# Another order of the first loads, busy-work matmuls in TensorE's early waits, and an early Sqrt table

**Profile.** One profiled execution on the slowest core, in us unless ns is written; L12 is line 12 of the kernel. 1 busy time (PEld: TensorE's weight loads), 2 busy tenths in 40 slices (PEclk: granted clock), 3 DMA queues, 4 the chain that ended last, 5 costly groups with the idle time before them and its releaser, 6 DMA issues.

```text
span 643.3 us, 8884 instructions; the slowest of 8 cores (633.9 to 643.3 us)
## 1 busy us (share of the span) xinstructions
PE 608.0 (95%) x3251; PEld 516.1 (80%) x3251; DVE 443.1 (69%) x613; ACT 385.6 (60%) x598; POOL 144.3 (22%) x151
## 2 busy tenths in 40 slices
PE   2899999999999999999999999999989888899996
PEld 1688999888887787888878788887768687899985
DVE  2874223543358887888888888876776879776775
ACT  2353222222268998989899898898720245754761
POOL 4410000000030033113303201020554049234015
PEclk9999999999999999999999999999998898789999
DMA  8336999443269484484677357000450061032002
GB/s 220 129 96 217 269 290 258 147 164 124 105 172 251 72 185 111 85 190 98 119 163 174 84 114 180 18 18 18 101 183 1 0 194 40 15 100 88 2 0 99
DMA packets 73954, 78.70 MB, mean 122 GB/s; under 512 B 34548, under 2 KB 56852, under 8 KB 73784
## 3 DMA queue, kind: packets, MB, share of 16 engines
q1 hardware_dynamic: 72040, 72.71, 42.7%
q0 software_dynamic: 1872, 5.43, 3.2%
HBM read 51.83 MB, written 26.29 MB: 121 GB/s over the span
## 4 chain that ended last, share of the span: by engine, by line
PE 85%; DVE 7%; DMA 3%; issue 2%; ACT 1%; POOLq 0%; POOL 0%; SPq 0%; DVEq 0%; ACTq 0%
PE a_ps L544 15%; PE a_ps L547 8%; PE a_ps_m L190 7%; PE a_ps L230 7%; PE a_ps L664 7%; PE a_ps L231 7%; PE a_ps L665 7%; PE a_ps L666 7%; PE f_ps_b L1203 4%; PE f_ps_i L1222 4%; PE f_ps_f L1167 3%; PE f_ps_a L1185 3%; PE p_ps L1002 3%; DMA o_raw<-in_x 2%; PE a_ps_m L199 1%
## 5 line engine op out<-in xcount | busy, mean ns | idle before, releaser
L219 DVE TENSOR_REDUCE a_mx<-a_ps_m 128x1 fp32r<-128x1024 f32 x96 | 117.4, 1223 | 35.8 <-PE a_ps_m L190 35.8
L258 DVE TENSOR_TENSOR a_pl<-x,xt 128x1024 fp32r<-128x1024 f32 x96 | 117.3, 1222 | 13.3 <-ACT xt L249 13.2
L241 ACT ACTIVATE x<-a_ps 128x1024 f32<-128x1024 f32 x96 | 97.9, 1020 | 19.3 <-PE a_ps L231 17.1
L249 ACT ACTIVATE xt<-x 128x1024 fp32r<-128x1024 f32 x96 | 101.7, 1060 | 2.8
L544 PE MATMUL a_ps<-vd,xt 128*128 128x512 f32 x288 | 89.6, 393 | 0.4 <-POOL rb L351 0.3
L230 PE MATMUL a_ps<-a_q,a_k 128*128 128x512 f32 x192 | 76.0, 396 | 0.0
L664 PE MATMUL a_ps<-xt,vd 128*128 128x512 f32 x192 | 75.7, 394 | 0.2 <-ACT x L277 0.2
L231 PE MATMUL a_ps<-a_q,a_k 128*128 128x512 f32 x192 | 75.7, 394 | 0.0
L665 PE MATMUL a_ps<-a_pl,vd 128*128 128x512 f32 x192 | 75.5, 393 | 0.0
L666 PE MATMUL a_ps<-xt,vd 128*128 128x512 f32 x192 | 75.3, 392 | 0.0
L544 PEld LDWEIGHTS a_ps<-vd,xt 128*128 128x128 f32 x288 | 54.3, 190 | 12.1 <-issue 0.6
(11 more groups left out here) (171 smaller groups left out, 1089.9 us busy)
## 6 DMA issues: line engine op xcount, KB each, us to landing
qk_scr<-x SPq DMA_DIRECT2D x24, 512.0 KB, 3.0
a_q<-qk_scr SPq DMA_DIRECT2D x36, 256.0 KB, 6.6
a_k<-qk_scr SPq DMA_DIRECT2D x36, 256.0 KB, 7.4
wp<-in_L_conv_w_qkv SPq DMA_DIRECT2D x9, 768.0 KB, 7.6
v_scr<-x SPq DMA_DIRECT2D x24, 256.0 KB, 4.9
vd<-v_scr SPq DMA_DIRECT2D x12, 512.0 KB, 9.2
w_scr<-xt POOLq DMA_DIRECT2D x8, 509.2 KB, 6.9
o_raw<-in_x SPq DMA_DIRECT2D x6, 512.0 KB, 11.8
```

Of the source, the lines that this page charges most:

```text
L219: dve.reduce_max(att.mx[:, r, c:c + 1], att.ps_m[:, :], axis=AX.X).then_inc(att.max_read, 1)
L241: act.activation(att.prob[:, s % RP, :], att.ps_s[:, s % RS, :], ACT.Exp, scale=1 / math.sqrt(D)).then_inc(att.exp_done, 1)
L249: act.activation(att.ph[:, s % RP, :], att.prob[:, s % RP, :], ACT.Copy).then_inc(att.hi_done, 1)
L258: dve.tensor_tensor(att.pl[:, w, :], att.prob[:, w, :], f(att.ph[:, w, :]), ALU.subtract).then_inc(att.lo_done, 1)
```

**Timings so far.**

| what | value |
|---|---|
| time, median of 3 runs (lowest to highest) | 644.11 us (644.09 to 645.94) |
| the profiled execution: time, span of its slowest core | 645.12 us, 643.3 us |
| spans of the 8 cores | 633.9 to 643.3 us |
| mean granted TensorE clock of the cores | 0.983 to 0.997 |
| busy, TensorE matmul | 608.0 us, 95% of the span |
| busy, VectorE | 443.1 us, 69% |
| busy, ScalarE | 385.6 us, 60% |
| busy, GpSimd | 144.3 us, 22% |
| first real product matmul (L544) starts | 22.26 us |
| product resumes with tile 3 | 35.03 us |

**Reference program.**

```python
def _gn(v, G=32, eps=1e-5):                    # no weights
    g = v.reshape(B_, G, C_ // G, H_, W_)
    return ((g - mean(g)) / sqrt(var(g) + eps)).reshape(v.shape)

# x is (8, 768, 32, 32) float32; 12 heads of 64
t = _gn(x) as (B, 1024, 768)
qkv = t @ w_qkv + b_qkv                        # w_qkv (768, 2304)
attn = softmax(q @ k^T * 64 ** -0.5)
x = x + (attn @ v) @ w_proj + b_proj           # layer 0
# layer 1: x + irfft2(two complex 8-block layers with a mask between, of rfft2(_gn(x)))
```

**Change tried.** The x tiles and the first weight chunk are loaded in another order: four x tiles, the first half of the chunk (its rows for tiles 0 to 2), two x tiles, the second half, and then the second chunk. The fourth tile's first half gets its `bn_stats` between the first aggregation and `vector_3`, the second half later, and VectorE's work on group 0 and on the statistics of tiles 3 to 5 is interleaved differently. ScalarE begins with a Sqrt of a few numbers ahead of its first Copy, whose result goes to a buffer that is overwritten, and splits the second half of the chunk just before piece (1, 1). TensorE runs 16 busy-work matmuls ahead of group 0's first sum, 4 ahead of its second and 8 behind it, in place of 8 behind the second only. Group 1's sums stand before pieces 5 and 6 of the product in place of 3 and 4.

```diff
--- before.py
+++ after.py
@@ -299,7 +299,7 @@
 
     LEAD_AT = [ITEMS - LEAD - 4 + s + (3 if s >= NT else 0) for s in range(LEAD)]
     TURN_AT = LEAD_AT[NT - 1] + 2
-    WARM = 8
+    WARM = (16, 4, 8)
     SCORES_AT = (ITEMS - 2, ITEMS - 1)
     with ExitStack() as ctx:
         sb = lambda n, s, d=F32: ctx.enter_context(nc.sbuf_tensor(n, s, d))
@@ -321,8 +321,9 @@
         ps_same = ps[:, 0:2, :].rearrange("p b n -> p (b n)")[:, 0:len(SAME_PAIRS) * P]
         x_loaded = [sem(f"q_x_loaded{t}") for t in range(CT)]
         w_loaded = [sem(f"q_w_loaded{r}") for r in range(2)]
+        w_first = [sem(f"q_w_first{k}") for k in range(2)]
         same_set, const_loaded, bias_loaded = sem("q_same_set"), sem("q_const_loaded"), sem("q_bias_loaded")
-        member_loaded, member_set, same_mm = sem("q_member_loaded"), sem("q_member_set"), sem("q_same_mm")
+        member_loaded, member_set, same_mm, sqrt_set = sem("q_member_loaded"), sem("q_member_set"), sem("q_same_mm"), sem("q_sqrt_set")
         bn_done, agg_done = sem("q_bn_done"), sem("q_agg_done")
         wh_done, wl_done = sem("q_wh_done"), sem("q_wl_done")
         norm_done, xh_done, xl_done = [sem(f"q_norm_done{h}") for h in range(2)], sem("q_xh_done"), [sem(f"q_xl_done{k}") for k in range(2)]
@@ -358,6 +359,11 @@
             eng.tensor_scalar(xs[:, t, hs], xs[:, t, hs], mean[:, t:t + 1], rstd[:, t:t + 1],
                               ALU.subtract, ALU.mult).then_inc(norm_done[h], 1)
 
+        def load_first(eng, k):
+
+            ts = slice(k * QT, (k + 1) * QT)
+            eng.dma_start(wst[:, 0, ts, :], w_qkv[k * QC:(k + 1) * QC, columns(0)].rearrange("(t p) n -> p t n", p=P)).then_inc(w_first[k], 16)
+
         def load_w(eng, ci):
             eng.dma_start(wst[:, ci % 2, :, :], w_qkv[:, columns(ci)].rearrange("(t p) n -> p t n", p=P)).then_inc(w_loaded[ci % 2], 16)
 
@@ -365,9 +371,10 @@
         def _(sp):
             sp.dma_start(member, member_in).then_inc(member_loaded, 16)
             for t in range(CT):
-                if t == QT:
-                    load_w(sp, 0)
+                if t == QT + 1:
+                    load_first(sp, 0)
                 sp.dma_start(xs[:, t, :], x[t * P:(t + 1) * P, :]).then_inc(x_loaded[t], 16)
+            load_first(sp, 1)
             load_w(sp, 1)
             for s, (ci, a, m) in enumerate(items):
                 kind, part = CHUNKS[ci]
@@ -417,21 +424,27 @@
             for q, n in ((att.shift_set, HB), (att.exp_done, ST), (att.hi_done, ST)):
                 act.sem_inc(q, n)
 
-            def split_weights(ci):
-                act.wait_ge(w_loaded[ci % 2], 16 * (ci // 2 + 1))
+            def split_weights(ci, parts=(0, 1)):
+                if ci:
+                    act.wait_ge(w_loaded[ci % 2], 16 * ((ci + 1) // 2))
                 if ci >= 2:
                     act.wait_ge(mm_done, starts[ci - 1])
-                for k in range(2):
+                for k in parts:
                     ts = slice(k * QT, (k + 1) * QT)
+                    if ci == 0:
+                        act.wait_ge(w_first[k], 16)
                     act.activation(wh[:, 1 - ci % 2, ts, :], wst[:, ci % 2, ts, :], ACT.Copy).then_inc(wh_done, 1)
 
             act.wait_ge(member_loaded, 16)
+            act.activation(small[0:GROUPS, 1, 0, :], member[:, 0:QT], ACT.Sqrt).then_inc(sqrt_set, 1)
             act.activation(member_r, member, ACT.Copy).then_inc(member_set, 1)
             act.wait_ge(same_mm, 1)
             act.activation(same[:, :, :], ps_same.rearrange("p (i n) -> p i n", n=P), ACT.Copy).then_inc(same_set, 1)
-            split_weights(0)
+            split_weights(0, (0,))
             groups[0].scalar_6(act)
             for h, t in X_ORDER:
+                if (h, t) == (1, 1):
+                    split_weights(0, (1,))
                 if (h, t) == (0, QT):
                     groups[1].scalar_6(act)
                 act.wait_ge(norm_done[h], t + 1)
@@ -471,9 +484,9 @@
                     dve.wait_ge(wh_done, 2 * ci + k + 1)
                     dve.tensor_tensor(wl[:, 1 - ci % 2, ts, :], wst[:, ci % 2, ts, :], f(wh[:, 1 - ci % 2, ts, :]), ALU.subtract).then_inc(wl_done, 1)
 
-            def stats(t):
+            def stats(t, halves=(0, 1)):
                 dve.wait_ge(x_loaded[t], 16)
-                for h in range(2):
+                for h in halves:
                     dve.bn_stats(bn[:, t, h, :], xs[:, t, h * HALF:(h + 1) * HALF]).then_inc(bn_done, 1)
 
             def aggregate(k):
@@ -486,21 +499,24 @@
             for t in range(QT):
                 stats(t)
             aggregate(0)
+            stats(QT, (0,))
             groups[0].vector_3(dve)
             split_weights(0, (0,))
-            stats(QT)
             groups[0].vector_5(dve)
             groups[0].vector_7(dve)
-            for t in range(QT):
-                norm(dve, 0, t)
+            norm(dve, 0, 0)
+            norm(dve, 0, 1)
             rest(dve, 0, 0, 0)
+            norm(dve, 0, 2)
+            stats(QT, (1,))
+            norm(dve, 1, 0)
             stats(QT + 1)
+            norm(dve, 1, 1)
+            norm(dve, 1, 2)
             stats(QT + 2)
             aggregate(1)
-            for t in range(QT):
-                norm(dve, 1, t)
+            groups[1].vector_3(dve)
             split_weights(0, (1,))
-            groups[1].vector_3(dve)
             groups[1].vector_5(dve)
             groups[1].vector_7(dve)
             for h in range(2):
@@ -552,20 +568,25 @@
                 k = int((h, t) in POOL_RESTS)
                 pe.wait_ge(xl_done[k], (VECTOR_RESTS, POOL_RESTS)[k].index((h, t)) + 1)
 
+            def warm(count):
+                for _ in range(count):
+                    pe.matmul(ps[:, BANKS - 2, :], same[:, 0, :], same[:, 0:HALF // P, :].rearrange("p i n -> p (i n)"), start=True, stop=True)
+
             pe.wait_ge(member_set, 1)
             for i, (a, b) in enumerate(SAME_PAIRS):
                 mm = pe.matmul(ps_same[:, i * P:(i + 1) * P], member_r[:, a * P:(a + 1) * P], member_r[:, b * P:(b + 1) * P],
                                start=True, stop=True)
             mm.then_inc(same_mm, 1)
             pe.wait_ge(same_set, 1)
+            warm(WARM[0])
             groups[0].tensor_2(pe)
+            warm(WARM[1])
             groups[0].tensor_4(pe)
-            for _ in range(WARM):
-                pe.matmul(ps[:, BANKS - 2, :], same[:, 0, :], same[:, 0:HALF // P, :].rearrange("p i n -> p (i n)"), start=True, stop=True)
+            warm(WARM[2])
             for n, (h, t) in enumerate(X_ORDER):
-                if n == QT:
+                if n == QT + 2:
                     groups[1].tensor_2(pe)
-                if n == QT + 1:
+                if n == QT + 3:
                     groups[1].tensor_4(pe)
                 if n % (2 * QT) == 0:
                     pe.wait_ge(wl_done, n // (2 * QT) + 1)
```

**Outcome.** Slower: a run takes 0.51% more time than it did.

The changed kernel takes 648.25 us (median of 8 runs), the kernel before 645.03 us in the runs beside it (8 runs). The ratio is 1.0051, 95% interval 1.0034 to 1.0069: slower by half a per cent, some 3.3 us, where 642.3 us and a gain of 1.8 us had been predicted. Some executions are disturbed and some per cent longer: ratios leave them out, the medians of all runs do not.

What follows compares the result with a forecast made beforehand. The prediction took the first 35 us as a chain of loads, statistics and splits, then TensorE as busy 95%. Gains of 1.4 + 0.3 + 0.3 = 2.0 us off 644.1, 1.8 kept, gave 642.3 us, range 640.9 to 644.6.

Steps and rivals of the forecast that it cites:

- the last pieces no longer cover 2.9 us: Behind group 1's second average, 32.14 to 35.03 us: the product no longer covers this stretch, so TensorE idles there.
- the way to end slower: TensorE at 1.2 GHz after the new idle time, ten matmuls at 0.45 us, first averages slow: about 645.5 us; slower 0.08.
- The early averages at the faster pace: Group 0's two averaging groups, 1.64 and 1.66 us, both expected at 0.94 us after busy work: 1.4 us gained.
- the statistics moved out of their way: Fourth tile's statistics on VectorE, from 17.91 us, no longer hold the second average's result: 0.3 us gained.
- The two sides of the second group: Group 1, two pieces later: VectorE's 1.28 us step shortens, but TensorE idles after the second average; net some 0.3 us gained.
- The loads and the early table: Start of the kernel: nothing moves up to 14.44 us, third x tile still third, Sqrt table off the chain; no term in the sum.
- A gain before the stream is a gain at the end: Behind the first 35 us TensorE is busy 95% of the span, so each microsecond gained before was expected at the end.

**Why the prediction was wrong.**

**The main cause.** The change moves the sums of the second group of channels two pieces of the product later. Behind the last of them stands a chain on other engines: VectorE's reduction, ScalarE's Sqrt, reciprocal, normalization, and the split into two parts. It takes 2.9 us in both kernels. Before, two pieces' matmuls ran beside it; now none are left, and TensorE idles for 2.89 us in every core. Around the end of that wait its granted clock fell to 0.50, which is 1.2 GHz, in all 8 cores, and the 108 matmuls behind took 26.3 to 27.5 us. With eleven busy-work matmuls in that wait and nothing else touched, no core's clock fell, the 108 took 24.7 to 24.8 us in every core, and the kernel's ratio to the one before went from 1.0051 (1.0034 to 1.0069) to 1.0012 (0.9996 to 1.0028), some 2.5 us back; the two intervals together leave 1.0 to 4.1 us open. With the new order kept and the added early busy work taken out the ratio was 1.0049 (1.0031 to 1.0067). With the old order restored as well, and only the loads and the table as changed, it was 0.9999 (0.9977 to 1.0021). So the new order is enough for the whole loss, about 0.5%, and most of it is the clock behind the wait. Which share VectorE's new order has, beside the new places of the sums, was not tested apart.

**Was the wait foreseen?** Yes, in size: the prediction read off the rows that the last pieces no longer cover 2.9 us and that TensorE would idle. It also named this fall to 1.2 GHz, with some ten matmuls at half pace, as the way to end slower, at about 645.5 us. The step that failed is the weight given to it: a chance of 0.08 for slower, and nothing in the sum. The evidence lay in the trace of the kernel before, in cores other than the slowest: four of its eight cores fell to the half clock behind waits of only 1.1 to 1.3 us, and those took 28.9 to 29.9 us from the second sum to the end of the pieces' product, against 28.6 in the others. The slowest core, the only one whose rows were read, was one of the lucky four. Two windows of the kernel before, first of one that fell (core 4), then of the slowest (core 6); the third number from the end is the granted clock:

```profile
32.00:36.00 4.00, 4.00 (x12) 3.16 (x11) 3.68 (x7) 1.70 (x4) 1.38 (x1) 0.57 0.01 4
32.00:36.00 4.00, 3.94 (x18) 3.02 (x18) 3.28 (x7) 1.88 (x4) 1.36 (x1) 1.00 0.00 0
```

The TensorE page of the Trainium skill ("TensorE: Matmul & The Clock Gate", Part 1) says that the gated clock is the default state, which activity lifts and idleness brings back, and that its gate knows only two ratios, half and full. The traces agree: every granted clock recorded in them is 0.5 or 1.0, and three matmuls take 1.28 us at the one and 0.69 us at the other.

**The early averages at the faster pace, and the statistics moved out of their way: 1.4 and 0.3 us promised.** Part came. From group 0's first sum to the first product matmul the mean core takes 6.63 us in place of 7.80, a gain of 1.17 us. In the slowest cores the 0.3 us came: VectorE's reduction follows the second sum at once (0.02 us), where the fourth tile's statistics had held it for 0.27 us. The 1.4 us did not come whole, for two reasons. The first is the clock. In five of eight cores it fell again after the first busy work, which had ended 1.0 to 3.1 us before the first sum there; a core with 1.6 us kept its clock. In three of the five a sum ran slow again: the slowest core's second took 1.65 us, as slow as ever. The second is VectorE. Both sums were fast in five cores. In four of them nothing held the result, and the gain was 1.6 to 2.0 us, about what had been promised. In the fifth (core 0) the second sum ended at 15.64 us and its reduction (L139) began at 16.68 us, behind a split of weights that had itself waited for ScalarE:

```profile
15.80 0.96 DVE L485 TENSOR_TENSOR xt<-wp,xt 128x768 fp32r<-128x768 f32 x1 [1.15 <-ACT xt L436]
16.68 0.16 DVE L139 TENSOR_REDUCE q_small<-a_ps 128x3 f32<-128x6 f32 x1
```

With the busy work alone, and VectorE's work as before, both sums were fast in five cores too, but the same split and the fourth tile's statistics stood between the second sum and its reduction (1.0 to 2.5 us after the sum's end), and the first product matmul came no sooner (7.99 us).

**The two sides of the second group: 0.3 us net gain promised.** The sign was wrong. By the prediction's own rows the wait that could go was 1.29 us and the new one 2.9 us, so that no gain was in them. The removal did happen: VectorE's two slow steps between the sums, 1.28 and 1.19 us in the slowest core before, took 0.16 us each, and the wait ahead of the second sum is gone. But the new order made other steps slow in their place. A small VectorE step that takes 0.16 us alone took 1.29 us in the changed kernel, and two normalizations of 0.5 us took 1.5 us each, since VectorE now normalizes while GpSimd splits:

```profile
20.69 1.51 DVE L359 TENSOR_SCALAR o_raw<-o_raw,q_mean,q_rstd 128x512 f32<-128x512 f32 x1
...
22.72 0.53 DVE L359 TENSOR_SCALAR o_raw<-o_raw,q_mean,q_rstd 128x512 f32<-128x512 f32 x1
...
27.96 1.29 DVE L111 TENSOR_SCALAR q_small<-q_mv 128x3 f32<-128x3 f32 x1
...
30.60 0.16 DVE L124 TENSOR_TENSOR q_small<-q_mv,q_mean 128x3 f32<-128x3 f32 x1
```

```profile
20.64 1.27 POOL L352 TENSOR_TENSOR rb<-o_raw,vd 128x512 fp32r<-128x512 f32 x1 [12.32 <-ACT vd L451]
22.94 2.72 POOL L352 TENSOR_TENSOR rb<-o_raw,vd 128x512 fp32r<-128x512 f32 x2 [1.03 <-ACT vd L451]
26.69 2.53 POOL L352 TENSOR_TENSOR rb<-o_raw,vd 128x512 fp32r<-128x512 f32 x2 [1.03 <-ACT vd L451]
```

These are rows of the changed kernel's timeline, VectorE and then GpSimd, alone. The normalization at 22.72 us began while GpSimd was idle and took 0.53 us. The Trainium skill ("GPSIMD Engine Reference", 1. Specifications) says that GpSimd shares its interfaces to on-chip memory with VectorE, and that some kinds of VectorE instructions contend for them. The durations agree. What this comes to is seen where both kernels have done the same work, 36 matmuls of the product and both sums of the second group. TensorE needs 13.8 to 14.5 us for it in the changed kernel, with 3.53 us of idling on the mean; before it was 12.6 to 12.8 us in the four cores whose clock did not fall, and 1.65 us of idling on the mean of all. With no low clock in any core, the new order without the early busy work took 46.4 us from the first sum to the end of the pieces' product, 1.1 us more than the cores of the kernel before whose clock did not fall. So the net is a loss of 1.1 us without any clock effect, about as much as the faster averages gained.

**The loads and the early table: near nothing promised, nothing found.** With them alone the ratio was 0.9999.

**A gain before the stream is a gain at the end.** In the traces the mean core had lost 1.97 us where the pieces' product ends, at 61 us, and the kernel lost 3.3 us. The executions together say where most of the rest is. The mean core took 641.9 us in the changed kernel (7 executions) and 639.5 us in the kernel before (20, beside the later runs), a loss of 2.4 us. The slowest core, which sets the kernel's time, lies further above the mean core in the changed kernel: 4.5 us, 3.5 before. Single cores differ by the clock behind 455 us, far from the change. Windows of the kernel before from there to the end, of its fastest core and of its slowest:

```profile
455.00:633.90 178.90, 159.33 (x1078) 141.89 (x1076) 139.12 (x274) 86.00 (x212) 74.84 (x55) 0.99 0.24 74
455.00:643.30 188.30, 168.81 (x1084) 151.57 (x1082) 138.91 (x277) 88.14 (x215) 75.95 (x55) 0.94 0.23 70
```

Behind 61 us a core has the half clock for 3.9 to 22.2 us in the kernel before and for 10.7 to 22.1 us in the changed one. The cores took 575.5 to 583.5 us there before and 579.4 to 583.9 us after. With half of the half-clock time taken off, an estimate of what it costs, all sixteen need 572 to 575 us. Whether the change makes these late stretches longer is open.

**The added busy work has a price that stays open.** Alone it made the kernel slower by 0.28% (interval 0.12 to 0.43), and its mean core took 640.9 us (9 executions), 1.4 us more than before, although in its trace the mean core was only some 0.5 us later at 60 us. With the old order and all the rest of the change the ratio was 1.0030, the same again. In the new order the busy work cost nothing that can be seen (1.0051 with it, 1.0049 without), so the two losses do not add up. The half clocks that it provokes early were seen in 8 of 8 cores; that they are the whole of its cost was not shown.

**What to carry to other kernels.**

Before moving a small dependent step on TensorE later, count what still runs behind it while its result makes the round of the other engines; if nothing does, put independent or busy work there, as the eleven matmuls did here for some 2.5 us. Busy work ahead of a wait for data helps only if it lasts until the data are there, and if nothing else is awaited behind it: ended 1 to 3 us early, it left the clock to fall in five of eight cores, and without VectorE's work moved out of the way the faster sums waited for it. And look at the granted clock of all eight cores, not of the slowest alone, since half of them may already show what the change will bring to all. Compare two orders where both have done the same work, not where one step has moved.

**What the runs showed of the hardware.**

- Of 16 core traces with the wait of 2.89 us, 15 had the half clock behind it; of 16 with the wait filled to 0.25 us, none; of the 16 with waits of 1.1 to 1.3 us (one of them 0.25 us), 7; of 16 with waits of 1.5 to 2.0 us, 8. One episode adds 1.6 us to the 108 matmuls (26.3 against 24.7 us), the longer ones up to 2.9 us (27.66 us).
- The fall and the new work do not keep one order. In the eight cores of the changed kernel the granted clock fell from 1.4 us before the product resumed to 1.1 us after. Where it came last, the first matmuls still ran at 2.4 GHz (0.70 us for the first two); where it had come before, they were slow from the first (1.19 us).
- Beside one of GpSimd's splits of 128x512 (1.3 us) a VectorE step of 0.16 us took 1.29 us, and a normalization of 0.5 us took 1.5 us.
- More work on TensorE can raise the mean clock of a core: with the wait filled, the mean granted clock was 0.9855 (10 executions), against 0.9819 for the changed kernel without the filling (7).
